# A node's shift by its edge count, moved from a one-row matrix product to VectorE

## The edit

The counts of a block's nodes are loaded as one row into all 128 partitions instead of one. `c` is now made as two columns of 128 (`c_col`), and VectorE adds `c` times the counts to the first product in its bank, after TensorE and before ScalarE's ReLU. TensorE's two one-row products per block (four instructions, as each f32 product is two) are gone. The buffer of counts moves to a free place, and a semaphore is shared so that the new one fits.

```diff
             def load_degs(run, n):
...
-                    sp.wait_ge(hid_summed, nth(run, n) - 2 + 1)
-                sp.dma_start(deg_now[:, q % 2, 0:size], deg_dram[:, first:first + size]).then_inc(deg_in[q % 2], 16)
+                    sp.wait_ge(deg_added, q - 2 + 1)
+                sp.dma_start(deg_now[:, q % 2, 0:size],
+                             deg_dram[:, first:first + size].rearrange("o n -> (o n)").partition_broadcast(P)).then_inc(deg_in[q % 2], 16)
...
             def mlp_hid(run, n):
...
-                act.wait_ge(hid_summed, b + 1)
+                if run > 1:
+                    act.wait_ge(deg_added, nth(run - 2, n) + 1)
+                else:
+                    act.wait_ge(hid_summed, b + 1)
...
             def scale_wa(run):
-                act.wait_ge(c_summed, run - 1)
-                nc.scalar.copy(c_row[:, :], bank[7][0:1, 0:D])
+                act.wait_ge(c_summed, 2 * (run - 2) + 1)
...
             def mlp_first(run, n):
...
-                if run > 1:
-                    q = nth(run - 2, n)
-                    pe.wait_ge(deg_in[q % 2], 16 * (q // 2 + 1))
...
                         ins = pe.matmul(to, wgt(run, 0, k, m), agg[:, k, idx * NODES_B:idx * NODES_B + size],
-                                        start=(k == 0), stop=(run <= 1 and k == HALVES - 1))
-                    if run > 1:
-                        ins = pe.matmul(to, c_row[0:1, m * P:(m + 1) * P], deg_now[0:1, q % 2, 0:size], start=False, stop=True)
+                                        start=(k == 0), stop=(k == HALVES - 1))
...
             def sum_c(run):
...
-                for k in range(HALVES):
-                    ins = pe.matmul(bank[7][0:1, 0:D], bn_w[:, 4, k:k + 1], w_gnn[:, LAYER_OF[run], 0, k, :],
-                                    start=(k == 0), stop=(k == HALVES - 1))
+                for m in range(HALVES):
+                    for k in range(HALVES):
+                        ins = pe.matmul(bank[7][:, m:m + 1], wgt(run, 0, k, m), bn_w[:, 4, k:k + 1],
+                                        start=(k == 0), stop=(k == HALVES - 1))
...
+            def take_c(run):
+
+                dve.wait_ge(c_summed, 2 * (run - 2) + 1)
+                dve.tensor_copy(c_col[:, :], bank[7][:, 0:HALVES]).then_inc(c_summed, 1)
+
+            def mlp_degs(run, n):
+
+                _, size, is_short = block_of(run, n)
+                bank_1 = places(is_short)[3][0]
+                q = nth(run - 2, n)
+                dve.wait_ge(c_summed, 2 * (run - 2) + 2)
+                dve.wait_ge(hid_summed, nth(run, n) + 1)
+                dve.wait_ge(deg_in[q % 2], 16 * (q // 2 + 1))
+                for m in range(HALVES):
+                    to = bank_1[:, m * NODES_B:m * NODES_B + size]
+                    ins = dve.scalar_tensor_tensor(out=to, in0=deg_now[:, q % 2, 0:size], scalar=c_col[:, m:m + 1], in1=to,
+                                                   op0=ALU.mult, op1=ALU.add)
+                ins.then_inc(deg_added, 1)
...
                 for s in range(SLOTS_END[run]):
                     if s + 1 < slots_of(run):
                         one_hots(run, s + 1)
+                    if s in PLAN[run]:
+                        mlp_degs(run, ORDER[run].index(PLAN[run][s]))
...
                         add_sums(run, s - 2, evictions)
+                    if s == C_ROW_AT:
+                        take_c(run)
                     mlp_steps(run, s)
...
             def finish_layer(run):
+                if run > 1:
+                    mlp_degs(run, FULL - 1)
+                    mlp_degs(run, FULL)
```

More of the change, by code:

```diff
@@ L335, in gnn_moe_program @@
         a_late = placed("a_late", [P, A_RING[2], PASS_COLS[2]], F32R, A_0)
-        assert A_0 + A_RING[2] * PASS_COLS[2] <= ROWS0
+        DEG_NOW_0 = A_0 + A_RING[2] * PASS_COLS[2]
+        deg_now = placed("deg_now", [P, 2, NODES_B], F32, DEG_NOW_0)
+        assert DEG_NOW_0 + 2 * NODES_B <= ROWS0
         at = 0
@@ L411, in gnn_moe_program @@
         late_row = sb("late_row", [1, 3, GROUPS])
-        deg_now = late_row[:, :, :].rearrange("p a g -> p (a g)")[:, 0:2 * NODES_B].rearrange("p (s n) -> p s n", s=2)
         general_f = sb("general_f", [1, 4])
@@ L416, in gnn_moe_program @@
         later_flag = sb("later_flag", [1, 1], I32)
-        c_row = sb("c_row", [1, D])
+        c_col = sb("c_col", [P, HALVES])
         slow_idx = sb("slow_idx", [P, 1], I32)
@@ L578, in gnn_moe_program @@
         zero_rows = sem("zero_rows")
-        wins_spread, wins_counted, wins_turned = sem("wins_spread"), sem("wins_counted"), sem("wins_turned")
+        wins_spread, wins_counted = sem("wins_spread"), sem("wins_counted")
         hot_ready = sem("hot_ready")
@@ L599, in gnn_moe_program @@
         hid_summed = sem("hid_summed")
+        deg_added = sem("deg_added")
         hid_ready = sem("hid_ready")
@@ L1602, in fast_first @@
                 pe.wait_ge(wins_counted, 1)
-                pe.transpose(bank[6][0:1, 0:WINDOWS], win_count[0:WINDOWS, :], ident[0:WINDOWS, 0:WINDOWS]).then_inc(wins_turned, 1)
+                pe.transpose(bank[6][0:1, 0:WINDOWS], win_count[0:WINDOWS, :], ident[0:WINDOWS, 0:WINDOWS]).then_inc(wins_spread, 1)
                 for s in range(SLOTS_END[0]):
@@ L2037, in slow_layer @@
                 for n in range(FULL - 1):
+                    if run > 1:
+                        mlp_degs(run, n)
                     mlp_keep(run, n)
@@ L2090, in prepare_build @@
                 dve.sem_inc(wins_counted, 1)
-                dve.wait_ge(wins_turned, 1)
+                dve.wait_ge(wins_spread, 2)
                 link_fast(dve.tensor_scalar(win_first[:, :], bank[6][0:1, 0:WINDOWS], -1.0, 0.0, ALU.add, ALU.max))
```

## The program it belongs to

```python
def gin(h, Wa, ba, Wb, bb):
    agg = h + jax.ops.segment_sum(h[src], dst, num_segments=n)
    hid = jax.nn.relu(agg @ Wa + ba)
    return hid @ Wb + bb
def bn(h, g, b):
    return (h - h.mean(axis=0)) * jax.lax.rsqrt(h.var(axis=0) + EPS) * g + b
h = bn(jax.nn.relu(gin(x, W1a, b1a, W1b, b1b)), g1, be1)
h = bn(jax.nn.relu(gin(h, W2a, b2a, W2b, b2b)), g2, be2)
h = bn(jax.nn.relu(gin(h, W3a, b3a, W3b, b3b)), g3, be3)
```

## The kernel as it stood

| what | value |
|---|---|
| time, median of 3 | 2813.14 us |
| the profiled execution's own time / its span | 2825.4 us / 2823.7 us |
| TensorE busy over the span | 2346.9 us (83%) |
| GpSimd busy | 1732.7 us (61%) |
| VectorE / ScalarE busy | 1312.8 us (46%) / 1184.0 us (42%) |
| TensorE busy, 1250 to 1350 us (run 2) | 97.34 of 100 us, granted clock 0.98 |
| TensorE busy, 2150 to 2250 us (end of run 3) | 71.94 of 100 us, granted clock 0.67 |
| the one-row products (L1468) | first at 1143.2 us, last at 2241.5 us |

### Its profile

The page is one execution under the profiler, slowest core; times in us unless marked ns, Lnnn a source line. Parts: engine busy times, 40 slices in busy tenths (PEclk is TensorE's granted clock), DMA queues, the critical chain, the costliest instruction groups (busy, mean ns, idle before and its releaser), DMA issues. The chain is left out here.

```text
span 2823.7 us, 40805 instructions
## 1 busy us (share of the span) xinstructions
PE 2346.9 (83%) x12546; PEld 1897.8 (67%) x12546; DVE 1312.8 (46%) x3010; ACT 1184.0 (42%) x2316; POOL 1732.7 (61%) x1680
## 2 busy tenths in 40 slices
PE   2566887879898788999999988989997672799998
PEld 1344665656666676787887767877775472688887
DVE  5666666667776322222223212222222263476676
ACT  3233554555556343444443333433431151364553
POOL 3777776667777647776776556776777306144344
PEclk8578999999999899999998999999997665899999
DMA  6767999999999879998988878997977674233322
GB/s 210 237 182 230 325 310 299 295 301 334 318 310 340 297 263 332 321 325 307 333 305 281 282 253 282 310 315 266 310 250 204 196 234 142 85 120 95 107 94 45
DMA packets 297896, 708.99 MB, mean 251 GB/s; under 512 B 36035, under 2 KB 151820, under 8 KB 290009
## 3 DMA queue, kind: packets, MB, share of 16 engines
q0 software_dynamic: 123056, 394.64, 42.7%
q1 hardware_dynamic: 172458, 310.22, 31.9%
q10 hardware_dynamic: 2176, 1.63, 0.2%
HBM read 608.89 MB, written 95.15 MB: 249 GB/s over the span
## 5 line engine op out<-in xcount | busy, mean ns | idle before, releaser
L1027 POOL DMA_INDIRECT rows<-h_dram,idx_cols x1432 | 1486.6, 1038 | 644.1 <-issue 409.8
L1641 PE MATMUL bank<-a_late,h_late 128*128 128x512 f32 x2400 | 618.6, 407 | 21.8 <-issue 10.9
L1641 PEld LDWEIGHTS bank<-a_late,h_late 128*128 128x128 f32 x2400 | 452.1, 194 | 129.5 <-issue 32.9
L1538 PE MATMUL bank<-rows,onehot 128*128 128x256 f32 (+1 forms) x1432 | 411.5, 317 | 142.6 <-issue 103.8
L2061 DVE TENSOR_TENSOR agg<-agg,bank 128x256 f32 x358 | 148.9, 416 | 754.3 <-PE bank L1551 751.3
L1538 PEld LDWEIGHTS bank<-rows,onehot 128*128 128x128 f32 x1432 | 289.0, 202 | 166.7 <-issue 157.8
L1540 PE MATMUL bank<-rows,onehot 128*128 128x256 f32 x1432 | 381.9, 296 | 0.0
L1224 ACT COPY partial<-bank 128x256 f32<-128x256 f32 (+1 forms) x358 | 133.7, 374 | 590.5 <-PE bank L1540 590.4
L2045 DVE TENSOR_TENSOR onehot<-iota,rel_cols 128x512 fp32r<-128x512 f32 x358 | 245.7, 687 | 208.6 <-PE bank L1540 201.0
L1277 ACT CAST a_late<-a_late 128x1024 fp32r<-128x1024 uint8 x300 | 304.6, 1049 | 13.9 <-issue 7.5
L1540 PEld LDWEIGHTS bank<-rows,onehot 128*128 128x128 f32 x1432 | 291.7, 204 | 0.2
(11 more groups left out here) (262 smaller groups left out, 3068.9 us busy)
## 6 DMA issues: line engine op xcount, KB each, us to landing
h_late<-h_dram SPq DMA_DIRECT2D x60, 1280.0 KB, 8.1
h_first<-h_dram SPq DMA_DIRECT2D x100, 512.0 KB, 8.7
a_late<-a_dram SPq DMA_DIRECT2D x60, 640.0 KB, 7.6
h_dram<-row_out SPq DMA_DIRECT2D x48, 512.0 KB, 5.2
rows<-h_dram,idx_cols POOLq DMA_INDIRECT x1432, 5.0
a_dram<-stage SPq DMA_DIRECT2D x12, 1600.0 KB, 7.8
agg<-in_L_ffn_w_dram SPq DMA_DIRECT2D x16, 1024.0 KB, 5.2
a_first<-a_dram SPq DMA_DIRECT2D x100, 128.0 KB, 8.1
```

Source lines behind the costliest of these rows:

```text
L1027: pool.indirect_dma_start(row_slot(o)[:, c, 0:2 * D].bitcast(F32), None, h_dram[LAYER_OF[run]], bass.IndirectOffsetOnAxis(ap=idx_cols[:, c ...
L1538: pe.matmul(to[:, 0:width], onehot[:, o % 2, c, :], row_slot(o)[:, c, D:D + width], start=(c == 0), stop=False)
L1641: ins = pe.matmul(bank[per_half * m + w][:, :], h_of(run)[:, q, i, part * D + m * P:part * D + (m + 1) * P], a_of(run)[:, t % A_RING[run], ...
```

## Measured

Run time went down by 1.2%.

The changed kernel took 2776.48 us (median of 4 runs, 2768.84 to 2783.94) against 2810.74 us for the kernel before beside it: ratio 0.9884, 95% interval 0.9842 to 0.9927, so about 33 us less (20 to 44). Timed again beside the kernel before, later: 2785.98 against 2815.77 us, ratio 0.9887 (0.9862 to 0.9911).

The account below looks back on a forecast made before the run. TensorE was taken to bound the second layer, with GpSimd the next bound and setting the pace in most of the third. Savings of 29, 4 and 3 us sum to 36 us, giving 2777 us, range 2750 to 2806.

Parts of the forecast that it names:

- What TensorE gets back: Each block's first product on TensorE: about 1.7 us saved, 25 blocks per layer, some 43 us a layer.
- How much comes back in run 2: Second layer: GpSimd, which waits 54.2 us for TensorE, is the next bound, so 29 us come back.
- Run 3's gathers: Larger part of the third layer: GpSimd waits only 9.1 us for TensorE and sets the pace, so 4 us.
- 3 us for the start of run 3 and the ends of both layers: Third layer's start and the two layer ends, where the last blocks stand alone: 3 us more saved.
- VectorE and the wide loads are off the path: Per block, VectorE's two 0.42 us operations, the ReLU about 1 us later and 128 KB of counts cost nothing.
- The strongest way to the other side: VectorE, in order, delays `agg` additions and one-hots; TensorE waits 1 us for each of 50 blocks: 2863 us; slower 0.06.

Follow-up runs that it names:

- the second trace of the changed kernel: The changed kernel without further edits, timed and traced again beside the kernel without VectorE's additions: 2785.98 us, ratio 0.9887 to the kernel before.

## Afterwards

### Why the prediction held, and where a term missed

The main cause of the outcome is TensorE's time in run 2, the second layer. There the gathers on GpSimd stood waiting for TensorE to free a buffer of the ring, and the one-row products held TensorE 1.74 us per block. With one-row products of zeros put back into the changed kernel in run 2 alone, it took 2811.98 us, ratio 0.9980 (0.9955 to 1.0006) to the kernel before beside it: the gain was gone, as far as the times resolve. With them in run 3, the third layer, alone it took 2789.08 us, ratio 0.9873 (0.9839 to 0.9907): the gain was there. The changed kernel itself had 0.9884 and 0.9887.

- *What TensorE gets back: about 1.7 us per block, from the lengths of the first product with one-row products and the second without.* Right: a block's first product fell from 3.27 to 1.53 us. What the prediction did not see is its make-up. Zeros over 128 rows in place of one, with the same columns and instructions, held TensorE 2.40 us: 0.87 us of the saving are columns, and 0.86 us go with the single row. The traces put these down to the change between one-row and 128-row products: they show 0.33 us of idle time, with nothing waited for, ahead of the weight loads at each of the four changes in a block, and none with 128 rows. The Trainium skill (TensorEngine Tiling (Array Packing), Key Properties) says that changing the tiling mode drains TensorE; the 0.33 us agree with that if a one-row product counts as another mode, which no run here shows.
- *How much comes back in run 2: 29 of 43 us, as GpSimd becomes the next bound.* Right in the mechanism and near in the size. Run 2 took 631 to 634 us in the three kernels with one-row products in it and 602, 605 and 612 us in three traces without, a difference of 26 us by the means and of 18 to 32 us by the single traces. GpSimd's wait for TensorE in run 2 was 51 to 57 us with one-row products and 21.7, 24.5 and 34.3 us without. With half of TensorE's saving (the zeros over 128 rows) the kernel already stood at 0.9897 (0.9860 to 0.9934), not told apart from the changed kernel.
- *Run 3's gathers: 4 us.* Not shown. They took 564.5 to 578.1 us with one-row products in run 3 and 560.8 to 569.3 us without. The means are 6.6 us apart, but the ranges overlap, and the highest value is the kernel before's alone. That GpSimd sets the pace there held: in the changed kernel its own work and issue, 423.6 and 129.8 us, fill 553.4 of 569.3 us.
- *3 us for the start of run 3 and the ends of both layers.* Mis-sized: the end of run 3 alone gave 7 us, 29 to 30 us against 22 to 23 us in seven timelines. The term is about two blocks at the 1.7 us read in the middle of run 2, at a granted clock of 1.00. At the end of run 3 TensorE had sunk to 1.2 GHz (0.50), where the first product of the last two blocks took 10.0 us with one-row products and 5.6 us without; and without them the clock then rose, and the second product took 2.9 in place of 5.5 us. The two differences, 4.4 and 2.6 us, make up the 7 us. What the start of run 3 and the end of run 2 gave was not told apart from their layers.
- *VectorE and the wide loads are off the path.* Held as far as the times go: without VectorE's additions the kernel took 2786.98 us, with them 2785.98 us beside it, and with the one-row zeros put back in both layers, additions and wide loads included, it was no slower than the kernel before (0.9982, interval 0.9953 to 1.0012). The strongest way to the other side was that VectorE stands in its queue and holds up TensorE. VectorE did stand, 24.9 us in all in run 2, waiting for first products, but TensorE's weight loads waited only 1.5 us there for VectorE's one-hots, against 0.6 us before, and in the block read from the timeline the ReLU ended 2.85 us ahead of its reader, the second product. A cost of some microseconds is not excluded.

The sum was 36 us, and the first comparison gave 33 us (20 to 44). That it came out so near is in part luck: run 2 gave some 3 us less than its 29 us, the 4 us of run 3's gathers are not shown, and the end of run 3 gave 4 us more than all that was put down for the starts and ends of layers.

### What to carry to other kernels

While a second engine sets nearly the same pace, a saving on the busiest one is worth no more than what the second now waits for it: read that wait (here 57 us of GpSimd in the second layer, 21 us in the third) before pricing it, layer by layer. A product with one row among full ones cost TensorE here 0.87 us of columns per block and as much again for having one row, so a term of that kind is better given to an idle engine, or padded to full rows when it must stay (2793.51 us in place of 2814.03 us here, tried with zeros alone). The last blocks of a stage, where nothing runs beside them, are priced at the clock that the profile grants there.

### What was not expected of the hardware

In the kernel before, with one-row products between the full ones, TensorE's clock did not rise over the products of the last two blocks of run 3, though its records leave no gap: the first product was 10.00 of 10.00 us busy at a granted clock of 0.50 (1.2 GHz), and the second stayed at 0.50 for its 5.5 us. The other two kernels with one-row products in run 3 showed the same (0.50 and 0.51). In the five traces without them the clock rose to 2.4 GHz at latest early in the second product, which then took 2.9 to 3.1 us. In three of these it rose in the course of the first product already: the mean over it was 0.58 in the second trace of the changed kernel, 0.63 with one-row products in run 2 alone, and 0.66 with zeros over 128 rows. The Trainium skill (TensorE: Matmul & The Clock Gate, Part 1) says that "the default state is throttled, and activity releases the throttle"; the five traces agree, and in the three others the clock stayed down through 15 us of records without a gap. The ends of products are modelled in these records, so pauses inside them are not excluded: the weight loads were busy 6.18 of 10.00 us in the kernel before and 4.44 of 5.60 us in the changed one. The cause is not settled by these runs.
